# First layer's K slots copied inside SBUF from a second projection, mask work shared out anew, and value groups turned back in pairs

**Trace summary.** One profiled execution on the slowest core, in us unless ns is written; L12 is line 12 of the kernel. 1 busy time (PEld: TensorE's weight loads), 2 busy tenths in 40 slices (PEclk: granted clock), 3 DMA queues, 4 the chain that ended last, 5 costly groups with the idle time before them and its releaser, 6 DMA issues.

```text
span 371.3 us, 6352 instructions; the slowest of 8 cores (361.9 to 371.3 us)
## 1 busy us (share of the span) xinstructions
PE 338.2 (91%) x2341; PEld 207.1 (56%) x2347; DVE 213.9 (58%) x579; ACT 176.5 (48%) x358; POOL 105.4 (28%) x152
## 2 busy tenths in 40 slices
PE   7989987989899988999988999999889998899984
PEld 2435434237334435989944666666479954455363
DVE  3797654864566823744439556654632139896543
ACT  2227862861465856433544543343264524566351
POOL 3221680060300100794020655455137012000000
PEclk9999998999956999999999999999999999899999
DMA  7599971018870052000091000000230000000000
GB/s 208 125 195 339 270 273 45 1 30 172 216 252 2 2 139 61 1 2 0 0 379 76 0 2 0 2 0 2 71 137 0 3 0 3 0 2 3 0 2 15
DMA packets 10692, 28.09 MB, mean 76 GB/s; under 512 B 1627, under 2 KB 5284, under 8 KB 10276
## 3 DMA queue, kind: packets, MB, share of 16 engines
q1 hardware_dynamic: 10228, 26.83, 24.9%
q10 hardware_dynamic: 432, 0.85, 0.9%
HBM read 26.18 MB, written 1.44 MB: 74 GB/s over the span
## 4 chain that ended last, share of the span: by engine, by line
PE 65%; DVE 10%; issue 9%; ACT 8%; POOL 3%; POOLq 0%; DVEq 0%; ACTq 0%
PE ps L857 10%; PE ps L1240 8%; PE ps L872 7%; PE ps L433 5%; PE ps L1272 4%; PE ps L451 4%; PE ps L432 3%; PE ps L416 3%; DVE junk L619 2%; PE ps L114 2%; PE ps L1108 2%; DVE sc L629 2%; PE ps L1218 2%; PE ps L391 2%; ACT pbuf L576 2%
## 5 line engine op out<-in xcount | busy, mean ns | idle before, releaser
L619 DVE CUSTOM_DVE_ANT_0 junk<-ps,masks 128x512 bf16<-128x512 f32 x64 | 41.2, 689 | 13.1 <-PE ps L416 12.7
L857 PE MATMUL ps<-xn,weights_a 128*128 128x256 f32 x192 | 44.5, 381 | 1.3 <-ACT xn L199 1.0
L576 ACT ACTIVATE pbuf<-ps 128x512 f32<-128x512 f32 x64 | 35.5, 594 | 19.0 <-PE ps L433 18.8
L857 PEld LDWEIGHTS ps<-xn,weights_a 128*128 128x128 f32 x192 | 35.2, 190 | 5.9 <-ACT xn L199 1.2
L433 PE MATMUL ps<-qs,ks 98*128 98x256 bf16 (+1 forms) x192 | 37.7, 294 | 0.7 <-ACT pbuf L576 0.4
L1318 ACT ACTIVATE pbuf<-ps 128x512 f32<-128x512 f32 x32 | 19.1, 597 | 35.1 <-PE ps L1240 35.1
L114 PE MATMUL ps<-identb 128*128 128x512 bf16 (+1 forms) x108 | 31.8, 419 | 2.5 <-DVE ps L1900 2.5
L1240 PE MATMUL ps<-weights_b,ks 128*128 128x256 f32 (+1 forms) x128 | 30.5, 381 | 0.0
L451 PE MATMUL ps<-pbuf,vs 128*9 128x256 f32 x384 | 29.7, 394 | 0.8 <-ACT turn L580 0.7
L1343 POOL TENSOR_TENSOR sc<-pbuf 128x512 f32<-128x512 f32 x15 | 19.0, 1268 | 37.8 <-ACT pbuf L1318 37.7
L1355 DVE TENSOR_REDUCE mx<-ps 128x1 f32<-128x512 f32 x32 | 20.6, 685 | 12.3 <-PE ps L1218 7.3
(11 more groups left out here) (250 smaller groups left out, 607.1 us busy)
## 6 DMA issues: line engine op xcount, KB each, us to landing
weights_a<-in_ffn_w SPq DMA_DIRECT2D x8, 512.0 KB, 12.8
weights_a<-in_ffn_w SPq DMA_DIRECT2D x2, 2048.0 KB, 11.6
ks<-k_slots SPq DMA_DIRECT2D x9, 384.0 KB, 7.2
wide<-in_wide_w SPq DMA_DIRECT2D x1, 2048.0 KB, 24.5
weights_b<-in_ffn_w SPq DMA_DIRECT2D x4, 512.0 KB, 25.7
weights_a<-in_ffn_w1a SPq DMA_DIRECT2D x4, 512.0 KB, 8.9
weights_a<-in_ffn_w1b SPq DMA_DIRECT2D x4, 512.0 KB, 10.3
k_slots<-kparts SPq DMA_DIRECT2D x9, 128.0 KB, 2.7
```

Source lines behind the costliest of these rows:

```text
L576: act.activation(c.pT[g % 2][:, n % GROUP, 2 * hf:2 * hf + 2, :], scores, ACT.Exp).then_inc(s["exped"].sem, 1)
L619: dve.tensor_tensor_reduce(c.junk[:, k, :], c.ps[2 * (u % 2) + k][:, :], other[q], 1.0, -3.4e38, ALU.add, ALU.max, c.mx[:, q, n:n + 1]).th ...
L857: ins = pe.matmul(c.ps[i % 4][:, g * S:g * S + S], w[:, e, f * P:f * P + P], c.xnT[:, :], start=True, stop=True)
```

**Old kernel.**

| | before |
|---|---|
| time, median of 3 runs | 371.43 us (368.86 to 391.1) |
| the profiled execution's own time | 373.03 us |
| its span on the slowest core (core 2) | 371.3 us, granted clock 0.968 |
| span of core 1 and of core 4 | 362.1 and 361.9 us, granted clock 1.000 both |
| TensorE busy on core 2 | 338.2 us (91%) |
| VectorE, ScalarE, GpSimd busy | 213.9, 176.5, 105.4 us |
| chain that ended last | TensorE 65%, VectorE 10%, issue 9%, ScalarE 8% |
| idle TensorE before L416, waiting for VectorE's L355 and L619, 0 to 75 us | 1.3 + 0.6 us |

**Task.**

```python
h = layernorm(x)                               # [256, 128]
q = split_heads(h @ Wq + bq)                   # 16 heads of 8
k = split_heads(ctx @ Wk + bk)                 # 512 keys
v = split_heads(ctx @ Wv + bv)
scores = einsum('hqd,hkd->hqk', q, k) / sqrt(8)
scores = where(mask == 0, -1e9, scores)        # layer 0: mask [256, 512]
x = x + merge_heads(softmax(scores) @ v) @ Wo + bo
# then layer 0's feed-forward part: 8 routed experts; layers 1 to 3 follow
```

**Change tried.** In layer 0, K is projected twice: once with the weights as they come, by dimension, which `slots_direct` copies from SBUF to the slot rows by nine DMAs of 128 KB (three on ScalarE's queue), and once by head (`tensor_heads`) for the row maxima. The zero slots are filled by DMA from a zeroed tile. Some first loads are issued only after an earlier one has landed. The lead of layer 0 goes from 4 to 2, and the mask halves of VectorE from three of four in pairs 4 to 7 to one of four in pairs 1 to 5 and three of four in pairs 6 and 7. At the end of the three narrow layers value groups 0 and 1, and 2 and 3, are turned and normalised together. Warming matmuls are added around norms 1 and 2 and in the first routed part, and one set before layer 0's query projection is dropped.

```diff
...
     def __init__(self, core, layer, banks, ks_free):
-        only = int(layer == 1)
-        super().__init__(core, f"kv{layer}", {"k_mm": 1, "v_mm": 1, "k_ev": 1, "ch": 2, "split": 1, "v_cp": 1, "kd_out": 16 * PARTS,
-                                              "ks_in": 16 * PARTS, "ks_rest": 16 * PARTS, "km": only, "km_in": 16 * only}, kind="kv")
+        only, later = int(layer == 1), int(layer > 0)
+        super().__init__(core, f"kv{layer}", {"k_mm": 1, "v_mm": 1, "k_ev": 1, "ch": 2, "split": 1, "v_cp": 1, "kd_out": 16 * PARTS * later,
+                                              "ks_in": 16 * PARTS * (1 if later else PARTS), "ks_rest": 16 * PARTS * later, "km": only, "km_in": 16 * only,
+                                              "kh_mm": 1 - later, "kh_ev": 1 - later}, kind="kv")
         self.layer, self.banks, self.ks_free = layer, banks, ks_free
         self.before, core.last_kv = core.last_kv, self
         self.rest, self.parts = core.krest[layer], core.kparts[layer]
+        self.slots_in = self.s["ks_in"].at(16 * PARTS * (1 if later else PARTS))
         self.vs = core.vs[layer]
...
     def tensor(self, pe):
         c, s = self.core, self.s
+        if self.layer == 0:
+            pe.wait_ge(*c.attn_w_in[0].at(16))
+            pe.wait_ge(*c.ctx_in.at(16))
+            pe.matmul(self.banks[0][:, :], self.w[:, 1, :], c.ctxT[:, :], start=True, stop=True).then_inc(s["k_mm"].sem, 1)
+            return
         pe.wait_ge(*c.w_turned.at(c.wk_turned[self.layer]))
         pe.wait_ge(*c.ctx_in.at(16))
         pe.matmul(self.banks[0][:, :], c.wk[self.layer], c.ctxT[:, :], start=True, stop=True).then_inc(s["k_mm"].sem, 1)
+    def tensor_heads(self, pe):
+        c, s = self.core, self.s
+        pe.wait_ge(*c.w_turned.at(c.wk_turned[self.layer]))
+        pe.matmul(c.ps[1][:, :], c.wk[self.layer], c.ctxT[:, :], start=True, stop=True).then_inc(s["kh_mm"].sem, 1)
+    def scalar_heads(self, act):
+        c, s = self.core, self.s
+        act.wait_ge(*c.bqk_done.at(2))
+        act.wait_ge(*s["kh_mm"].at(1))
+        act.activation(c.k16_first, c.ps[1][:, :], ACT.Identity, bias=c.bqk[:, 1:2]).then_inc(s["kh_ev"].sem, 1)
...
         act.wait_ge(*s["k_mm"].at(1))
         if self.layer == 0:
-            act.wait_ge(*c.bqk_done.at(2))
-            act.activation(self.parts[:, 0, :], self.banks[0][:, :], ACT.Identity, bias=c.bqk[:, 1:2]).then_inc(s["k_ev"].sem, 1)
+            act.wait_ge(*c.cols_in.at(16))
+            act.activation(self.parts[:, 0, :], self.banks[0][:, :], ACT.Identity, bias=c.cols[:, COLS["bk"]:COLS["bk"] + 1]).then_inc(s["k_ev"].sem, 1)
         else:
...
         dve.wait_ge(*s["k_ev"].at(1))
         if self.layer == 0:
-            chain(dve.scalar_tensor_tensor(out=self.rest[:, :], in0=self.banks[0][:, :], scalar=c.bqk[:, 1:2], in1=self.parts[:, 0, :],
+            dve.wait_ge(*c.cols_in.at(16))
+            chain(dve.scalar_tensor_tensor(out=self.rest[:, :], in0=self.banks[0][:, :], scalar=c.cols[:, COLS["bk"]:COLS["bk"] + 1], in1=self.parts[:, 0, :],
                                            op0=ALU.add, op1=ALU.subtract))
...
         dve.tensor_tensor(self.parts[:, 2, :], self.rest[:, :], self.parts[:, 1, :], ALU.subtract).then_inc(s["split"].sem, 1)
+    def slots_direct(self, eng, part):
+        c, s = self.core, self.s
+        eng.wait_ge(*(s["k_ev"].at(1), s["ch"].at(2), s["split"].at(1))[part])
+        for block in range(PARTS):
+            at = block * PART_ROWS + part * DH
+            eng.dma_start(c.ks[at:at + DH, :, :], self.parts[:, part, :]).then_inc(s["ks_in"].sem, 16)
     def sync_out(self, sp):
         c, s = self.core, self.s
-        if self.before is not None:
+        if self.before.layer == 1:
...
         core.x_ready = [self.s["added"].at(q + 1) for q in range(QC)]
         self.s2_done = self.s["s2"].at(HEADS * 2)
-        self.k16 = core.kparts[layer][:, 0, :]
+        self.k16 = core.k16_first if layer == 0 else core.kparts[layer][:, 0, :]
         self.rows = MASK_ROW + 1 if layer == 1 else MASK_ROW
...
     def on_dve(self, i):
-        return self.biased and (i % 2 != 0 or i % 8 == 6) or self.masked and i >= 4 * self.lead and i % 4 != 0
+        return self.biased and (i % 2 != 0 or i % 8 == 6) or self.masked and i > 3 and i % 4 in ((1, 2, 3) if i >= 4 * (HP - 2) else (3,))
...
         for signal in self.late_waits:
             pe.wait_ge(*signal)
-        pe.wait_ge(*self.kv.s["ks_in"].at(16 * PARTS))
+        pe.wait_ge(*self.kv.slots_in)
         pe.wait_ge(*c.shift_rows.at(16))
+        if self.masked:
+            pe.wait_ge(*c.slot_zeros.at(16 * PARTS))
         if self.layer == 1:
...
         s = self.s
         pe.wait_ge(*s["slots_cp"].at(b + 1))
-        if 2 * b == GROUP:
+        if 2 * b == GROUP and self.layer > 0:
             pe.wait_ge(*self.kv.s["ks_rest"].at(16 * PARTS))
...
         self.leading(pe, 0)
         self.leading(pe, 1)
+        idle = c.ps[6]
         if project_values is not None:
+            pe.wait_ge(*s["q_p0"].at(2))
             project_values(pe)
+            idle = c.ps[4]
         pe.wait_ge(*c.picks.at(PART_SLOTS))
         self.slots(pe, 0)
         pe.wait_ge(*s["q_p0"].at(2))
-        keep_warm(c, pe, c.ps[6], 2)
+        keep_warm(c, pe, idle, 2)
         self.leading(pe, 2)
-        keep_warm(c, pe, c.ps[6], 3)
+        keep_warm(c, pe, idle, 3)
         self.shifts(pe, 0)
         self.leading(pe, 3)
         for u in range(4, 2 * lead):
-            keep_warm(c, pe, c.ps[6], 3)
+            keep_warm(c, pe, idle, 3)
             self.leading(pe, u)
...
                 self.leading(pe, 2 * (b + lead))
             self.values_at(pe, b, 0)
+            if b == HP - 2:
+                pe.wait_ge(*s["maxed"].at(2 * HEADS))
+                self.turn_back(pe, 0)
+                self.turn_back(pe, 1)
             if b + 1 < HP:
...
             if b + 1 < HP:
                 self.pair_scores(pe, b + 1)
-        pe.wait_ge(*s["maxed"].at(2 * HEADS))
-        self.turn_back(pe, 0)
-        self.turn_back(pe, 1)
-        self.values(pe, GROUPS - 1, 0)
-        self.values(pe, GROUPS - 1, 1)
-        self.turn_back(pe, 2)
-        self.values(pe, GROUPS - 1, 2)
-        self.values(pe, GROUPS - 1, 3)
+        for kc in range(KC):
+            self.values(pe, GROUPS - 1, kc)
+        self.turn_back(pe, GROUPS - 2)
         self.turn_back(pe, GROUPS - 1)
...
     def turned(self, g, q):
-        return self.core.ps[3][:, q * S:q * S + P] if g == GROUPS - 1 else self.core.ps[q][:, g * P:g * P + P]
+        bank = self.core.ps[3][:, q * S:q * S + S] if g >= GROUPS // 2 else self.core.ps[q][:, 0:S]
+        return bank[:, g % 2 * P:g % 2 * P + P]
...
             self.mask_rows(dve, 1)
         unit(1)
+        if self.masked:
+            self.mask_columns(dve)
         unit(2)
...
             self.head_rows(dve, i).then_inc(s["qz"].sem, 1)
         if self.masked:
-            self.mask_columns(dve)
             values_in(dve)
...
         c = self.core
         dve.wait_ge(*c.mcol_in.at(16))
+        dve.wait_ge(*c.slot_zeros.at(16 * PARTS))
         for half in range(2):
...
         rec = [c.rec[:, q, :].rearrange("p (u j o) -> p u j o", u=GROUPS, o=1) for q in range(QC)]
         att = [c.att[:, q, :].rearrange("p (j u d) -> p u j d", j=GROUP, u=GROUPS) for q in range(QC)]
-        dve.wait_ge(*s["pv"].at(GROUPS - 1))
-        dve.wait_ge(*s["u_cp"].at(GROUPS - 2))
-        dve.tensor_copy(c.uT[GROUPS - 2][:, :], self.value_bank(GROUPS - 2)[:, 0:S]).then_inc(s["u_cp"].sem, 1)
-        def normalise(groups, done):
+        def normalise(second):
+            groups = slice(GROUPS // 2 * second, GROUPS // 2 * second + GROUPS // 2)
             dve.wait_ge(*s["u_tr"].at(groups.stop))
-            n = groups.stop - groups.start
-            by_group = [(c.ps[q][:, 0:n * P] if n > 1 else self.turned(groups.start, q)).rearrange("p (u j c) -> p u j c", u=n, c=32)
+            by_group = [(c.ps[3][:, q * S:q * S + S] if second else c.ps[q][:, 0:S]).rearrange("p (u j c) -> p u j c", u=GROUPS // 2, c=32)
                         for q in range(QC)]
...
                 dve.reciprocal(rec[q][:, groups], by_group[q][:, :, :, DH:DH + 1]).then_inc(s["norm_ch"].sem, 1)
             for q in range(QC):
-                dve.wait_ge(*s["norm_ch"].at(done + q + 1))
+                dve.wait_ge(*s["norm_ch"].at(QC * second + q + 1))
                 dve.tensor_tensor(att[q][:, groups], by_group[q][:, :, :, 0:DH],
-                                  rec[q][:, groups].to_broadcast([P, n, GROUP, DH]), ALU.mult
+                                  rec[q][:, groups].to_broadcast([P, GROUPS // 2, GROUP, DH]), ALU.mult
                                   ).then_inc(s["normed"].sem, 1)
-        normalise(slice(0, GROUPS - 1), 0)
-        normalise(slice(GROUPS - 1, GROUPS), QC)
+        normalise(0)
+        dve.wait_ge(*s["pv"].at(GROUPS - 1))
+        dve.wait_ge(*s["u_cp"].at(GROUPS - 2))
```

(46 more changed lines are left out.)

**After the run.** New time over old: 1.0521, so slower.

The changed kernel takes 389.09 us (median of 5 runs, 388.64 to 392.08) against 371.43 us: the ratio to the kernel before is 1.0521, with a 95% interval of 1.0472 to 1.057. Its fastest core (376.7 us) is slower than the slowest before (371.3 us). A median is over all runs and a ratio only over those in which no half of the chip was disturbed, so the medians alone give 1.048.

The account below looks back on a forecast made before the run. The first attention layer was taken as TensorE-bound in its steady part, its start held by K through DRAM and row maxima. 371.4 - 4.2 (start, net) - 1.1 (turn-backs) = 366.1, less 1.1 (clock): 365.0 us, range 359.5 to 370.5.

Parts of the forecast that it names:

- The scores' start in the kernel before is held by K's way through DRAM and by the maxima of four pairs, not by readiness: First attention layer: pair ready at 17.92 us, scores at 24.18; removing both holds starts scores near 19.3 us, 4.9 us earlier.
- The nine copies are in at about 19 us, at 2.5 to 4.5 us for one: Start of layer 0: nine 128 KB K copies from SBUF to the slots land by about 19 us, before any score.
- The lead of 2 costs 0.7 us net on the path: Layer 0: leading matmuls (1.3 us) and a TensorE mask half (0.2 us) return, against about 0.8 us saved; 0.7 us lost.
- The turn-backs give 1.1 us over three layers: End of three narrow layers: one turn-back moves under ScalarE's copy, saving about 0.4 us each, 1.1 us in all.
- The added warming matmuls give 1.1 us of clock: Around two norms: warming matmuls may shorten stretches where the clock was 0.50 though TensorE was busy; 1.1 us taken.
- The strongest way to end slower: First attention layer: late copies idle TensorE, clock halves for some 14 us, costing about 7 us beyond the lost gain: 379 us.

**Why the prediction was wrong.**

It forecast 365.0 us (359.5 to 370.5) and gave 6% to a loss of over 2%; measured were 389.09 us, 5.2% slower. The main cause is where the K slots are copied to. Each of the twelve 128 KB copies goes into eight partitions, and such a copy takes 2.7 us however quiet the chip is (six alone: 16.1 us, against 5.2 us into 128 partitions). They pass one behind the other, and the first scores wait for the last. With the same copies sent to 128 partitions instead, in the same order in their queues (GpSimd zeroes the slot rows there, and K's values are left out of the scores), the kernel took 374.21 us, ratio 1.0015 (0.9955 to 1.0075) to the kernel before: the 5.2% are gone with the destination.

The steps, one by one:

- *The scores' start in the kernel before is held by K's way through DRAM and by the maxima of four pairs, not by readiness.* Right in kind: with the copies spread over 128 partitions the scores began at 17.7 to 19.8 us. But 18.52 us for the first pair and 24.18 us for the scores are readings of core 2 alone, the latest of the eight. At the median the pair was ready at 16.4 us and the scores began at 22.6 us, so even a start at 19.3 us was a gain of 3.3 us, not 4.9.
- *The nine copies are in at about 19 us, at 2.5 to 4.5 us for one.* This is the step that failed. The two landing times were those of a store to DRAM and of a load into 32 partitions, neither of them into eight; they were used as if the nine would overlap, and the three zero copies ahead of them, as large and as slow, were left out. The twelve copies took from 6.55 to 35.5 us, 2.4 us each. The first scores came at 35.4 us (median of the cores), 12.8 us later than before, not 4.9 us earlier. With the three zero copies taken away they came at 29.7 us.
- *The lead of 2 costs 0.7 us net on the path.* The mechanism was right, and the term twice as large: from the first scores to norm 1 it took 35.2 us with full clock, against 33.8 before, 1.4 us. Part of the miss is the price of a unit of row maxima: the prediction put 0.32 us on each of four, and its own row has 0.39 us for one unit's two matmuls.
- *The turn-backs give 1.1 us over three layers.* From norm 2 to the end, 271.1 us against 272.2 where the stretch was shortest: 1.1 us, for two of the three layers, where 0.7 were forecast, and with the warming matmuls of norm 2 in it. No run took this part alone.
- *The added warming matmuls give 1.1 us of clock.* Not seen. Norm 1 to norm 2 became 2.7 us longer on average. One part is a chain that the prediction didn't look at: GpSimd's 12.3 us of memsets stand behind the last row maxima. With these two pairs ahead instead of four, the memsets ended 1.8 us after the norm's statistics, the norm's power on GpSimd waited for them, and VectorE's wait for it grew from 0.89 to 2.63 us. That costs 1.7 us: two cores that had this wait and full clock, in a run with 90 warming matmuls ahead of the slots' wait, took 35.4 us against 33.6 before. The other part is the clock itself. All eight cores of the changed kernel ran some of this stretch at half clock (granted clock 0.91 to 0.95 over it), which is the 0.7 to 2.4 us above 35.4; before, five of eight kept 1.00. With the last memset moved behind the norm's power the wait was 0.89 us again, six of eight cores kept full clock, and these took 35.1 us. What the warming matmuls alone do to the clock no run shows.
- *The strongest way to end slower: late copies into eight partitions, an idle TensorE, half clock for some 14 us, 379 us.* This is what happened, but the sentence took 7 us for the clock, where half clock cost 3.1 us on average and 6.6 at most (90 warming matmuls through the wait took it away), and set no time for the wait itself, which was the larger part.

Averaged over the eight cores of the two profiled executions the loss adds up so: the scores began 12.4 us later, from there to norm 1 it took 4.0 us more (the order's 1.4 us, and half clock), from norm 1 to norm 2 2.7 us more, and from there to the end 1.7 us less. That makes 17.4 us (spans of 365.6 and 383.0 us); the median times are 17.7 us apart.

One thing is left half open. With K through DRAM again and all other parts kept, the kernel still took 380.13 us (ratio 1.0271, 1.0198 to 1.0344). Its first scores came no later than before (median 22.6 us in both). But TensorE waited 3.1 to 8.8 us for the slots, where the row maxima of two more pairs had kept it at work before, and half clock followed: 3.8 us more up to norm 1, and 3.0 us more between norms 1 and 2. So the lead of 4 looks like a filler of a wait that was there anyway. No run put the lead back alone, and none put back the first loads, which are issued some 2 us later.

**What to carry to other kernels.**

A DMA's landing time can be carried over only to a transfer with as many partitions on its narrow side. Count those first, add up all the transfers that one wait stands behind, the zeros too, and divide by the rate of that width rather than take the latency of one. When work is moved later on one engine (here the row maxima, from four pairs ahead to two), look at what stands behind it in the programs of its partners: 12.3 us of memsets that had hidden in slack became a wait of the next stage. Read a start over all cores before counting what an earlier one is worth: the core that was read here was 1.6 us later than the median. And what TensorE may wait for is worth a few warming matmuls if the wait is uncertain: in the run with K through DRAM seven of eight cores waited 4.0 to 8.8 us and took up their scores at half speed (0.39 to 0.40 us for the first matmul, not 0.28).

**What the runs showed of the hardware.**

- Six 128 KB copies in rows of 1 KB took 16.1 us into 8 partitions, 8.8 into 16, 7.7 into 32 and 5.2 into 128, and 15.0 us out of 8 into 128: the narrow side sets the pace, source or destination, SBUF or DRAM. Issuing can take longer too: behind the three zero copies six issues took 9.81 us instead of 3.79. Alone, six copies into 8 partitions were issued in 4.01 us, and six out of 8 partitions in 10.73.
- A wait of only 1.6 to 1.9 us before the first scores was followed by half clock on three of eight cores (granted clock 0.61 to 0.63 from 16 to 30 us), and these took 39.1 to 41.8 us from there to norm 1 where 35.3 us is the time at full clock. A fourth core waited 2.29 us and was granted 0.88 in the same window, so the length of the wait alone doesn't tell.
- A GpSimd memset of 3 partitions (1.80 us) beside two VectorE products of 128x128 f32 stretched these from 0.60 to 1.97 us, and one of 96 partitions (3.51 us) stretched two such products to 3.57 us. The Trainium skill, "SBUF — State Buffer", section "Who interferes with whom", has VectorE's two-port modes and GpSimd take turns at a shared pair of ports, the later one blocked until the other is done. By that rule, the trace agrees: the products ended at 57.20 us, just behind the memset at 57.06. Which of the two came first the records (55.23 and 55.26 us) are too close to tell.
